# Deformable sampling: the x hat weights reach all partitions through DRAM, with the expert loads interleaved

**Profile.** One profiled execution on the slowest core, in us unless ns is written; L12 is line 12 of the kernel. 1 busy time (PEld: TensorE's weight loads), 2 busy tenths in 40 slices (PEclk: granted clock), 3 DMA queues, 4 the chain that ended last, 5 costly groups with the idle time before them and its releaser, 6 DMA issues. The chain is left out here.

```text
span 292.4 us, 4947 instructions
## 1 busy us (share of the span) xinstructions
PE 247.0 (84%) x1442; PEld 200.9 (69%) x1443; DVE 201.2 (69%) x494; ACT 142.3 (49%) x252; POOL 97.8 (33%) x100
## 2 busy tenths in 40 slices
PE   6777699999993989976494499999999999999950
PEld 5556366655672989975483278887888888888840
DVE  0587957896787778788980258999675757666650
ACT  0276567762166767663200156666454545453620
POOL 3302533340103011004787003525354433444342
PEclk9997689999996699999589599999999999999996
DMA  6699960000290001112253662333333234333221
GB/s 216 162 364 384 387 226 3 0 0 0 86 340 8 2 0 38 36 37 93 97 183 111 167 214 40 56 53 59 52 57 56 55 45 68 54 55 48 43 31 23
DMA packets 24084, 28.89 MB, mean 99 GB/s; under 512 B 4096, under 2 KB 18944, under 8 KB 23936
## 3 DMA queue, kind: packets, MB, share of 16 engines
q1 hardware_dynamic: 16880, 20.25, 21.4%
q0 software_dynamic: 4368, 6.96, 13.0%
q10 hardware_dynamic: 2816, 1.43, 1.9%
HBM read 21.05 MB, written 7.59 MB: 98 GB/s over the span
## 5 line engine op out<-in xcount | busy, mean ns | idle before, releaser
L486 POOL DMA_INDIRECT out<-tiles,ids x23 | 42.6, 1854 | 76.2 <-DMA out<-tiles,ids 60.5
L1227 ACT ACTIVATE parts<-wo_all 128x1024 fp32r (+1 forms) x23 | 24.4, 1060 | 41.8 <-PE bank L955 41.8
L1698 DVE TENSOR_TENSOR parts<-wo_all,parts 128x1024 fp32r<-128x1024 f32 x23 | 28.2, 1226 | 12.7 <-ACT parts L1227 12.7
L922 PE MATMUL bank<-high,parts 128*128 (+1 forms) x92 | 31.6, 425 | 1.2 <-ACT parts L1233 0.9
L442 POOL TENSOR_TENSOR rstd<-var_e,neg_half 128x2 f32<-128x2 f32 (+2 forms) x13 | 9.8, 759 | 64.0 <-DVE var_e L1458 45.6
L926 PE MATMUL bank<-high,parts 128*128 (+1 forms) x92 | 29.4, 401 | 0.0
L1358 DVE TENSOR_TENSOR wo_all<-bank,wo_all 128x512 f32<-128x512 f32 x36 | 23.1, 684 | 6.5 <-PE bank L606 6.5
L449 POOL TENSOR_TENSOR parts<-wv_all,parts 64x512 fp32r<-64x512 f32 x12 | 16.1, 1346 | 32.4 <-DVE parts L1339 22.0
L458 POOL DMA_INDIRECT routed<-xrow,slot x16 | 20.8, 1299 | 5.5 <-issue 4.6
L722 PE MATMUL bank<-parts 128*128 128x256 f32 (+1 forms) x144 | 21.6, 308 | 0.7 <-ACT parts L1110 0.7
L1727 DVE TENSOR_SCALAR tiles<-bank,tiles 128x256 f32<-128x256 f32 x23 | 11.1, 483 | 14.6 <-PE bank L955 14.6
(11 more groups left out here) (190 smaller groups left out, 565.9 us busy)
## 6 DMA issues: line engine op xcount, KB each, us to landing
wg_all<-in_w_gate SPq DMA_DIRECT2D x8, 512.0 KB, 10.0
wv_all<-in_w_value SPq DMA_DIRECT2D x8, 512.0 KB, 11.6
wo_all<-in_w_out SPq DMA_DIRECT2D x8, 512.0 KB, 7.0
tiles<-routed SPq DMA_DIRECT2D x24, 132.5 KB, 2.1
sel_om_sb<-in_sel POOLq DMA_DIRECT2D x1, 1152.0 KB, 6.7
x_sb<-in_x SPq DMA_DIRECT2D x4, 256.0 KB, 4.7
out<-t_tok SPq DMA_DIRECT2D x4, 256.0 KB, 2.2
routed<-pad_rows SPq DMA_DIRECT2D x5, 132.5 KB, 3.0
```

The lines of the kernel that those rows point to most:

```text
L486: pool.indirect_dma_start(out, bass.IndirectOffsetOnAxis(ap=ids[:, slot_:slot_ + 1], axis=0), y_moe[:, slot_, :], None, compute_op=ALU.add ...
L922: pe.matmul(o, xgT[:, slot_, 0, k * P:(k + 1) * P], w_high(k), start=(k == 0), stop=False)
L1227: act.activation(wo_r[:, 0, :], wo_all[:, bass.ds(e * (FT * C), FT * C)], ACT.Copy).then_inc(S["wo_hi"], 1)
L1698: dve.tensor_tensor(wo_r[:, 1, :], wo_all[:, bass.ds(e * (FT * C), FT * C)], wo_r[:, 0, :].bitcast(F32), ALU.subtract).then_inc(S["wo_lo"], 1)
```

**Old kernel.**

| what | value |
|---|---|
| median of three runs | 296.78 us |
| the profiled execution, and its span | 294.26 us, 292.4 us |
| TensorE, VectorE, ScalarE, GpSimd busy | 84%, 69%, 49%, 33% |
| mean granted TensorE clock | 0.928 |
| moved by DMA, mean over the span | 28.89 MB, 99 GB/s |

**Reference program.**

```python
out = relu(group_norm(conv(x, w1)))                 # 64 channels
om  = conv(out, w_off, pad=1) + b_off               # 27 maps: 9 x offsets, 9 y offsets, 9 masks
px, py = grid_x + off_x, grid_y + off_y             # for each of 9 taps and 256 pixels
sampled = bilinear_sample(out, py, px) * sigmoid(mask)
out = relu(group_norm(einsum('bckhw,ock->bohw', sampled, w2)))
out = relu(group_norm(conv(out, w3)) + x)
```

**Patch.** The hats of x are no longer rounded, split and multiplied by selection matrices. SyncE stores the 48 rows of a chunk (16 for each of three taps, 512 columns each, 96 KB) from SBUF to DRAM, waits until the store has landed, and loads them three times over: for each tap a load repeats its 16 rows eight times to fill 128 partitions (256 KB). The result stands in six buffers instead of three; the store of chunk c waits until the products of chunk c - 2 are done. After each chunk's three loads, SyncE issues up to three expert loads (512 KB each) on the same queue, 14 in all, instead of all of them ahead. `bcast_x` on TensorE, the copy of its result on ScalarE, and VectorE's and GpSimd's work on x hats are gone; the products wait for the loads.

```diff
-NHX = 3
+NHX = 6
...
+            def broadcast_x(c):
+
+                sp.wait_ge(S["hat_a"], 2 * c + 1)
+                if c >= 2:
+                    sp.wait_ge(S["s_set"], G3 * (c - 1))
+                sp.dma_start(hats_x[c % 2], hat_t[0:16 * G3, c % 2, 0, :]).then_inc(S["hx_out"], 16)
+                sp.wait_ge(S["hx_out"], 16 * (c + 1))
+                for kk in range(G3):
+                    src = hats_x[c % 2, 16 * kk:16 * kk + 16, :].unsqueeze(0).broadcast_to([8, 16, 512])
+                    sp.dma_start(hx_at(G3 * c + kk), src).then_inc(S[f"hx_ld{c % 2}"], 16)
+
+            loads = [(wg_all, w_gate, e) for e in range(NE)] + [(wv_all, w_value, e) for e in range(NEARLY)]
+            for c in range(NCHUNK):
+                broadcast_x(c)
+                for dst, src, e in loads[c * 3:c * 3 + 3]:
+                    load_expert(dst, src, e, CT, "ld_up")
...
             def hats_low(c):
-                for a in range(2):
-                    hr = hat_r[CB:P, c % NHAT, a, :]
-                    pool.wait_ge(S["hat_hi"], 2 * c + a + 1)
-                    pool.tensor_tensor(hr, hat_t[CB:P, c % 2, a, :], hr.bitcast(F32), ALU.subtract).then_inc(S["hat_r_set"], 1)
+                hr = hat_r[CB:P, c % NHAT, :]
+                pool.wait_ge(S["hat_hi"], c + 1)
+                pool.tensor_tensor(hr, hat_t[CB:P, c % 2, 1, :], hr.bitcast(F32), ALU.subtract).then_inc(S["hat_r_set"], 1)
...
-            def bcast_x(i):
-                c, kk = divmod(i, G3)
-                pe.wait_ge(S["hat_r_set"], 2 * c + 1)
-                ...
-                pe.matmul(pb[0][:], sel_sb[:, SEL_HX + kk, :], hat_r[:, c % NHAT, 0, :], start=True, stop=True).then_inc(S["hx_mm"], 1)
...
-            def hat_x(i):
-                act.wait_ge(S["hx_mm"], i + 1)
-                ...
-                act.activation(hx_sb[:, i % NHX, :], pb[0][:], ACT.Copy).then_inc(S["hx_cp"], 1)
...
-            def hat_x(c):
-                ...
-                dve.tensor_copy(hat_r[:, c % NHAT, 0, :], hat_t[:, c % 2, 0, :]).then_inc(S["hat_hi"], 1)
...
             def hats_product(i):
                 dve.wait_ge(S["hy_mm"], i + 1)
-                dve.wait_ge(S["hx_cp"], i + 1)
+                if i % G3 == 0:
+                    dve.wait_ge(S[f"hx_ld{i // G3 % 2}"], 16 * G3 * (i // G3 // 2 + 1))
                 if i >= 2:
                     dve.wait_ge(S["fin_mm"], i - 1)
                 for t in range(2):
-                    ins = dve.tensor_tensor(s_sb[:, i % 2, t, :], pb[2 + 2 * (i % 2) + t][:], hx_sb[:, i % NHX, :], ALU.mult)
+                    ins = dve.tensor_tensor(s_sb[:, i % 2, t, :], pb[2 + 2 * (i % 2) + t][:], hx_at(i), ALU.mult)
                 ins.then_inc(S["s_set"], 1)
```

More of the change, by code:

```diff
@@ L85, in shape_constants @@
                             sel_om[row, j, a, g, c0:c0 + 16] = 1
-    sel_hx = np.zeros((P, G3, P), np.float32)
     sel_hy = np.zeros((P, G3, 2, P), np.float32)
@@ L92, in shape_constants @@
                 row = 64 * part + 16 * kk + q
-                sel_hx[row, kk, p % 16 == q] = 1
                 for t in range(2):
                     sel_hy[row, kk, t, p // 16 + 8 * t == q] = 1
-    sel = np.concatenate([sel_om.reshape(P, -1), sel_hx.reshape(P, -1), sel_hy.reshape(P, -1)], 1)
+    sel = np.concatenate([sel_om.reshape(P, -1), sel_hy.reshape(P, -1)], 1)
     grid = np.zeros((P, HW), np.float32)
@@ L134, in part @@
                 return ap.rearrange(f"p ({' '.join(letters)}) -> p {' '.join(letters)}", **dict(zip(letters, dims)))
+        hats_x = nc.dram_tensor("hats_x", (2, 16 * G3, 512), F32, kind="Internal").ap()
         routed = nc.dram_tensor("routed", (EMPTY + P, ROW), F32, kind="Internal").ap()
@@ L158, in conv_attn_moe_kernel @@
         NSEL_OM = 2 * 9
-        SEL_HX, SEL_HY = 0, G3
-        NSEL = SEL_HY + 2 * G3
-        conv_words = NSEL * P + 2 * K9 * CB + B * HW + 2 * HW + NHAT * 2 * 512
+        NSEL = 2 * G3
+        conv_words = NSEL * P + 2 * K9 * CB + B * HW + 2 * HW + NHAT * 512 + NHX // 2 * 512
         split_words = 2 * 2 * CT * P + 2 * FT * P + 2 * FT * C
@@ L169, in conv_attn_moe_kernel @@
         om_r = parts.part(2, HW)
-        hat_r = parts.part(NHAT, 2, 512)
+        hat_r = parts.part(NHAT, 512)
         sel_sb = parts.part(NSEL, P)
+        hx_more = nc.alloc_sbuf_tensor_at("hx_more", [P, NHX // 2 * 512], F32, offset=parts_at + 4 * parts.at)
         gate_sb = sb("gate_sb", [P, CT, NE])
@@ L189, in conv_attn_moe_kernel @@
         s_sb = late.part(2, 2, 512)
-        hx_sb = late.part(NHX, 512)
+        hx_late = late.part(NHX // 2, 512)
         hats.at = NEARLY * CT * FE
@@ L273, in conv_attn_moe_kernel @@
         names = """ld_x0 ld_x1 ld_x2 ld_x3 ld_w1 ld_w2 ld_conv ld_off ld_sel ld_w3 ld_attn ld_router ld_up ld_up2 ld_dn ld_dn2 pad_zero c1_mm gn1_st gn1_mm
-        gn1_var gn1_rs gn1_ab relu1 om_mm om_r_set r1_set w2_set y_mm y_ev_a y_ev_v sel_mm sel_ev hat_a hat_hi hat_r_set hx_mm hx_cp hy_mm
+        gn1_var gn1_rs gn1_ab relu1 om_mm om_r_set r1_set w2_set y_mm y_ev_a y_ev_v sel_mm sel_ev hat_a hat_hi hat_r_set hx_out hx_ld0 hx_ld1 hy_mm
         s_set fin_mm gn2_st gn2_mm gn2_var gn2_rs gn2_ab relu2 c3_mm gn3_st gn3_mm gn3_var gn3_rs res3 y_cm
@@ L297, in landed_at, with hx_at @@
             return 16 * (j // NSLOT + 1)
+        def hx_at(i):
+            n = i % NHX
+            return hx_late[:, n, :] if n < NHX // 2 else hx_more[:, (n - NHX // 2) * 512:(n - NHX // 2 + 1) * 512]
         YC = K9 * CB // 2
@@ L444, in hats_low @@
             def hats_low(c):
-                for a in range(2):
-                    hr = hat_r[CB:P, c % NHAT, a, :]
-                    pool.wait_ge(S["hat_hi"], 2 * c + a + 1)
-                    pool.tensor_tensor(hr, hat_t[CB:P, c % 2, a, :], hr.bitcast(F32), ALU.subtract).then_inc(S["hat_r_set"], 1)
-                pool.wait_ge(S["hat_r_set"], 2 * (c + 1))
+                hr = hat_r[CB:P, c % NHAT, :]
+                pool.wait_ge(S["hat_hi"], c + 1)
+                pool.tensor_tensor(hr, hat_t[CB:P, c % 2, 1, :], hr.bitcast(F32), ALU.subtract).then_inc(S["hat_r_set"], 1)
+                pool.wait_ge(S["hat_r_set"], c + 1)
             def scatter(i):
@@ L584, in taps_of_tile @@
                 last.then_inc(S["y_mm"], 1)
-            def bcast_x(i):
-                c, kk = divmod(i, G3)
-                pe.wait_ge(S["hat_r_set"], 2 * c + 1)
[L590 to L593, removed]
-                pe.matmul(pb[0][:], sel_sb[:, SEL_HX + kk, :], hat_r[:, c % NHAT, 0, :], start=True, stop=True).then_inc(S["hx_mm"], 1)
             def bcast_y(i):
                 c, kk = divmod(i, G3)
-                pe.wait_ge(S["hat_r_set"], 2 * (c + 1))
+                pe.wait_ge(S["hat_r_set"], c + 1)
                 if i >= 2:
@@ L605, in bcast_y @@
                 for t in range(2):
-                    last = pe.matmul(pb[2 + 2 * (i % 2) + t][:], sel_sb[:, SEL_HY + 2 * kk + t, :], hat_r[:, c % NHAT, 1, :],
+                    last = pe.matmul(pb[2 + 2 * (i % 2) + t][:], sel_sb[:, 2 * kk + t, :], hat_r[:, c % NHAT, :],
                                      start=True, stop=True)
@@ L647, in gn3_average @@
                 first = Q_GN3 + 4 * j
-                if j == 0:
-                    pe.wait_ge(S["hx_cp"], 2 * K9)
                 pe.matmul(pb[(0, 6)[j]][:, 0:8], g8, mv[:, first:first + 4].rearrange("p a b -> p (a b)"),
@@ L670, in _ @@
                 taps_of_tile(n)
-            bcast_x(0)
             bcast_y(0)
-            bcast_x(1)
             for i in range(2 * K9):
-                if i + 2 < 2 * K9:
-                    bcast_x(i + 2)
                 c, step = divmod(i, 3)
@@ L1021, in distance @@
                 if c >= 2:
-                    act.wait_ge(S["hat_r_set"], 2 * (c - 1))
+                    if a == 0:
+                        act.wait_ge(S["hx_out"], 16 * (c - 1))
+                    else:
+                        act.wait_ge(S["hat_r_set"], c - 1)
                 act.activation(hat_t[:, c % 2, a, :], pb[sel_bank(n)][:], ACT.Abs,
@@ L1035, in taps_of_tile @@
                 act.activation(y_out(n), pb[y_bank(n)][:, 0:YC], ACT.Copy).then_inc(S["y_ev_a"], 1)
-            def hat_x(i):
-                act.wait_ge(S["hx_mm"], i + 1)
-                if i >= NHX:
-                    act.wait_ge(S["s_set"], i - NHX + 1)
-                act.activation(hx_sb[:, i % NHX, :], pb[0][:], ACT.Copy).then_inc(S["hx_cp"], 1)
             def relu2(j):
@@ L1070, in _ @@
                 hat(c, 1)
-            hat_x(0)
-            hat_x(1)
             for i in range(2 * K9):
-                if i + 2 < 2 * K9:
-                    hat_x(i + 2)
                 c, step = divmod(i, 3)
@@ L1331, in _, with hat_y @@
                 ins.then_inc(S["om_r_set"], 1)
-            def hat_x(c):
+            def hat_y(c):
                 if c >= NHAT:
-                    dve.wait_ge(S["hy_mm"], 3 * (c - NHAT + 1))
-                dve.wait_ge(S["hat_a"], 2 * c + 1)
```

(7 more changed lines are left out.)

**Effect.** Change in run time: +12.0%.

| what | before | after |
|---|---|---|
| median | 296.71 us (4 runs, 295.72 to 297.7) | 332.25 us (4 runs, 330.11 to 334.2) |
| ratio to before, 95% interval | | 1.1196 (1.1118 to 1.1275) |
| profiled execution, and its span | 294.26 us, 292.4 us | 332.15 us, 330.3 us |
| last `sample` of the stage ends | 77.3 us | 110.3 us |
| from there to the first load of routed rows | 85.2 us | 89.8 us |

The changed kernel is 35.5 us slower (332.25 - 296.71). Between the two profiled executions 33.0 of the 37.9 us by which the spans differ arise up to the end of the sampling stage, 4.6 us between there and the experts.

The account below looks back on a forecast made before the run. The DMA queue was taken to bound the sampling stage: 25.7 + 33 + 14 gives 72.7 us for the last weights, stage end near 79, 2 us later than before, plus 1 us for the clock; 299.5 us, between 291.5 and 305.5.

Parts of the forecast that it names:

- TensorE gives back about 4 us, and the lighter VectorE one or two: Sampling stage: dropping the selection product from 18 steps saves 0.23 us each, about 4 us; lighter VectorE one or two more.
- Each store queues behind the experts of the chunk before and leaves the queue empty meanwhile: DMA queue, sampling stage: each store waits behind experts and must land before its loads; 2.3 us a chunk, 14 in six.
- 12.6 MB have to pass before the last weights are there, 33 us at 385 GB/s: DMA queue, sampling stage: experts 7.3 MB, broadcasts 4.7 MB and stores 0.6 MB pass at 385 GB/s, taking 33 us.
- the 79 us that were forecast: End of the sampling stage: last weights at 72.7 us, then three steps of 1.7 us and the last sample.
- the 8 of the forecast: Sampling stage: a chunk takes some 8 us by DMA, against 6 by the engines.
- TensorE's gaps may lower its clock, for 1 us more: TensorE: its gaps may lower its clock, put at 1 us more; what follows the stage should move with its end.

**Why the prediction was wrong.**

The direction was right (slower), the size was not: 299.5 us were forecast, 291.5 to 305.5 as the range, and 332.25 us measured. The main cause of the measured slowdown is the DMA queue in the sampling stage. A chunk's store, loads and experts took 13.2 us there, where the engines need 6.8 us a chunk, so the stage ended at 110.3 instead of 77.3 us. Two things make it so long: each broadcast load runs on half of the DMA engines, and the store of the next chunk has to wait behind the broadcasts and experts in the same queue. The forecast had the second; it missed the first, and the low rate at which broadcasts and experts move together.

- **TensorE gives back about 4 us, and the lighter VectorE one or two.** The size held. With stores and broadcast loads left out and the experts issued ahead, the stage ended at 72.9 us, 4.4 us ahead of the kernel before (about 72 was forecast), and the kernel took 292.17 us, 0.981 (0.976 to 0.986) of before. A chunk took the engines 6.8 us there, not 6, which changes nothing as long as the queue is slower.
- **Each store queues behind the experts of the chunk before and leaves the queue empty meanwhile.** The mechanism held. SyncE waited 46.8 us for six stores. With the broadcasts on all engines and the experts moved behind the last broadcast it waited 10.7 us, a cycle took 6.7 us, and the stage ended at 75.2 us. The empty gap was mis-sized little: 2.8 us between two cycles (42.6 to 45.4) where 2.3 were estimated.
- **12.6 MB have to pass before the last weights are there, 33 us at 385 GB/s.** This is the step that failed. That rate was read from a stretch with expert loads alone, and lent to loads of another shape. A cycle's 2.45 MB moved at 220 GB/s, 11.2 us instead of 6.4. From the first loads to the sixth chunk's it was 65.9 us, where 385 GB/s and gaps of 2.3 us give 42, so 24 us more. The last loads then took 7.3 us from issue to landing, where 385 GB/s gives 2 for their bytes, and the first hat came 2 us late. Together the last weights were there at 102.8 us, not at 72.7, and the stage ended 31 us after the 79 us that were forecast.
- **Why 220 GB/s: in part the half-used engines.** The source of each load has its eight repeats outermost. With broadcasts alone in the queue half of the engines were busy, at 128 to 205 GB/s, and after them half of the engines were left with the rest of the experts, at 205 GB/s. With the 16 rows outermost, the same bytes and nothing else changed but the partition on which a row lands, the kernel took 314.0 us, 18 us less, and a chunk 11.1 us instead of 13.2. The Trainium skill, DMA: Bandwidth & Descriptors, section Rules for kernel authors, says that an outermost dimension of fewer than 16, such as a leading broadcast of c copies, confines a DMA to at most c engines; the half-busy phases agree with it. But 11.1 us is still 3 more than the 8 of the forecast, and the stage still ended at 95.4 us, 16 after the forecast 79. Until the broadcasts of a chunk could be used, all engines moved 164 to 312 GB/s in that kernel, and 338 to 410 afterwards. So 385 GB/s was wrong for these loads beside experts even on all engines, and why is left open.
- **Not the repeated rows, in the main.** Loads of the same shape from 128 different rows left the time at 329.38 us, and a plain block of 128 different rows gave 316.62 us, no better than 314.0 us with the 16 rows repeated inside.
- **What the order in the queue costs.** From all engines with experts between the chunks to all engines with experts behind, the end of the stage moved from 95.4 to 75.2 us. Of the 35 us by which the stage ended too late against that, 20 thus go with the experts in between, their bytes, the wait behind them and the low rate beside them together; of the other 15, 2 are the later first hat of that execution and 13 go with the engines that the loads can't use. With the experts ahead, the broadcasts as they are, a chunk took 8.2 us, but the first store stood behind all of them and the kernel still took 318.95 us.
- **TensorE's gaps may lower its clock, for 1 us more.** Too small. In the first chunk TensorE worked 0.54 of 5 us, its granted clock fell to 0.50, and the next 5 us ran at that level, with a sample at 1.97 instead of 1.08 us; over 27.7 to 110.4 us the clock was 0.73, where it had been 0.91 in the stage before. Part of this is hidden in the wait for the weights, but not at the end: from 97.4 to 104.5 us TensorE was busy for 7.04 of 7.1 us at a clock of 0.51, and the last weights, there at 102.8, were used at 104.56 without a wait for them. What follows the stage did not just move with it, as forecast: the stretch up to the experts took 89.8 us instead of 85.2. In its second five us TensorE was busy for 4.94 us as before the change, but at a clock of 0.77 instead of 1.00. Without stores and broadcasts the clock was 0.74 there and the stretch 90.0 us; with the 16 rows outermost it was 1.00 and 85.2 us. So these 4.6 us go with the clock, and not with the loads as such; what brings the clock down earlier is left open.

Two things are not settled. While broadcasts on half of the engines and experts were in flight together, all 16 engines showed as busy and moved only about 200 GB/s, half of the 384 to 399 that they moved when the broadcasts were through; different rows in the same shape raised it to 225 to 312, so the repeats have a part in it, but the kernel was only 2.9 us faster for it. What the rest is, no run tells. And a plain block of 128 rows still left a cycle of 10.6 us, about 2 us over the 8.7 that 385 GB/s and a gap of 2.3 us would give.

**What to carry to other kernels.**

A rate read from one transfer holds for that shape and that company: look at which dimension is outermost in a broadcast load, and at whether the DMA row shows all or half of the engines, before bytes are divided by the best rate of the page. A short dependent transfer (store, wait, load) should not share a queue with bulk loads issued between its steps: here the store's wait was 1.8 us on average with no expert in the queue, and 7.8 on average, 9.8 at most, with experts between the steps. No run gave the chain a queue of its own. And bulk loads have a deadline of their own: moving them behind the stage freed the stage, and then ScalarE waited 5.7 us for the experts.

**What the runs showed of the hardware.**

- A DMA of 256 KB whose source names eight repeats first kept half of the 16 DMA engines busy, at 128 to 205 GB/s; with 16 rows first all were in use.
- While such loads and loads of 512 KB were in flight together, all engines were busy at about 200 GB/s in total; as soon as the broadcasts were through it was 384 to 399 GB/s.
- TensorE's granted clock was 0.50 in a stretch where it waited for the loads (36 to 41 us, busy for 0.54 us) and still 0.50 in the next (41 to 46 us, busy throughout), where a sample took 1.97 us instead of 1.08.
